# Weight tiles of blocks 2 and 3: turned by TensorE inside the products instead of by transposing transfers

## The chip, the cores and the metric

The kernel runs on one core of a Trainium2 chip. The metric is the device time of one execution, in microseconds.

## What is computed

A gated block of a Flamingo model: cross attention of 8 x 100 query rows to 8 x 722 context rows of width 2048, then a linear layer of 2048 x 2048 with 6-bit weights. Both are added to the residual stream through a tanh gate.

```python
def _L0_xattn_ref(query, key):
    a = jnp.einsum('bqd,bkd->bqk', query, key)
    e = jax.nn.softmax(a, axis=-1)
    return jnp.einsum('bqk,bkd->bqd', e, key)
...
    # dequantize: three int32 of a row hold four 6-bit values
    v0 = p[:, :, 0] & 63
    v1 = p[:, :, 0] >> 6 & 63
    v2 = p[:, :, 1] & 63
    v3 = p[:, :, 2] & 63
    ...
    w = (unpacked.astype(jnp.float32) - zero_point) * scale
    return jnp.einsum('bsk,nk->bsn', x, w) + bias
...
x = x + jnp.tanh(g_xattn[0]) * _L0_xattn_ref(_layernorm(x, axis=-1), ctx_4096)
x = x + jnp.tanh(g_ffn[0]) * _L0_ffn_ref(_layernorm(x, axis=-1), qweight, scale, zero_point, bias)
```

Shapes: x (8, 100, 2048), context (8, 722, 2048), packed weights (2048, 1536) of int32.

## The kernel before

The kernel is written without a scheduler: each engine has its own program, in the order of the text, and engines wait for each other through semaphores (`wait_ge`, `then_inc`).

Attention runs over the 8 batches. TensorE transposes rows and context, computes scores with a high and a low part of each number, and multiplies the probabilities with the context. After it each batch's rows are normalized and written to memory in between.

The linear layer takes the 800 rows as 7 row tiles (six of 128 and a tail of 32, `MT` = 7) and the 2048 output columns as 4 blocks of 512 (`NB` = 4). A product is one row tile with one block: 16 chunks of the inner dimension, each with a high and a low half of x, so 32 matmuls of 128x512 in fp16 (`multiply`, L898). The tail row tile is done with four strips of 32 columns side by side (`multiply_tail`, L911), which ScalarE copies out (`strips`, L500) and one more matmul folds (`add_strips`, L919). In a block TensorE does products 0 to 4, the tail, product 5, the fold. Results go round six PSUM banks, two called S and four called pv; j = nb * 7 + m numbers the products.

A block needs its weights with the inner dimension on the partitions. A weight tile n holds 128 of the output columns (4 tiles per block, n = 0 to 15, `RT` = 4) and comes to be in these steps:
- SyncE loads the packed rows, 768 KB (`load_w`, L282). It does so for tile n + 2 after it has sent the result of the product beside which tile n is unpacked.
- VectorE unpacks it into fp16 numbers with a bias of 1024 + 32 (`unpack`, L636 to L641), in five instructions; the last one raises `s_u`. Two buffers take turns.
- Tiles 0 to 7 are then transposed by TensorE, 16 transposes of 128x128 into two PSUM banks T0 and T1 (`weights`, L871), inside the last attention products and those of block 0, and ScalarE evicts the two banks into WT while it takes the bias off (`copied`, L431).
- Tiles 8 to 15 (blocks 2 and 3) go another way (`weights_dma`). ScalarE converts the unpacked tile into a buffer `wn` in xa (L489) and issues a transposing transfer from there into WT (L493). Tile (nb + 1) * 4 + m is unpacked and sent at product m of block nb, for m = 0 to 3 and nb = 1 and 2.

```python
def w_tiles_after(nb, m):
    return [(nb + 1) * RT + m] if nb >= 1 and nb + 1 < NB and m < RT else []
```

WT has two halves that alternate between blocks. At the first product of blocks 2 and 3 TensorE waits for the four transfers (`s_wt`).

VectorE's program for blocks 1 to 3 is, per product j: unpack the tile if there is one, prepare product j + 1 (`before`, L665 and L668), and finish product j (`after`, L676 and L679), which waits for `s_y`, the end of that product on TensorE. So a tile is unpacked right after the product before has been finished. At the head of a block, products 5 and 6 (the fold) of the block before have been finished just ahead.

SyncE, per product: send the result (L335), load a residual tile (L301), load a weight tile (L282).

Of the kernel before, what the change touches and what calls it, by code (L numbers as in the profile page):

```python
# [7 lines left out]
F16 = mybir.dt.float16  # L8
# [3 lines left out]
ACT = mybir.ActivationFunctionType  # L12
# [7 lines left out]
def flamingo_block(nc, x, ctx_in, g_xattn, g_ffn, qweight, wscale, wzero, wbias, out):  # L20
# [7 lines left out]
    P = 128  # L28
# [26 lines left out]
    with ExitStack() as stack:  # L55
# [6 lines left out]
        def sem(name):  # L62
            return stack.enter_context(nc.semaphore(name))
# [34 lines left out]
        def region(par, t, n=1):  # L98
# [3 lines left out]
        unp = [region(0, 2)[:, k * 1024:(k + 1) * 1024].bitcast(U16).rearrange("p (j g) -> p j g", j=4) for k in range(2)]  # L102
        WT = [region(0, 3, 2).bitcast(F16).rearrange("p (c n) -> p c n", c=CH),
              region(1, 2, 2).bitcast(F16).rearrange("p (c n) -> p c n", c=CH)]
        wn = [xa[:, k * 1024:(k + 1) * 1024].bitcast(F16) for k in range(2)]
        parts = E[:, :, :].rearrange("p g k -> p (g k)")[:, 0:512]
        scB, bB, cB = (extra[:, 2 + k, :] for k in range(3))
        xrow = [xa, extra[:, 5, :]]
# [63 lines left out]
        s_fold = sem("s_fold")  # L172
        s_strips = sem("s_strips")
        s_parts = sem("s_parts")
        s_wn = sem("s_wn")
        s_wt = [sem(f"s_wt{k}") for k in range(RT)]
        s_y = sem("s_y")
        s_acc = sem("s_acc")
        s_e1 = sem("s_e1")
# [37 lines left out]
        fill("W", RT + 2, 2)  # L217
        fill("x", 5, 4)
        fill("x", 6, 1)
        fill("W", RT + 3, 2)  # L220

        def bank(kind, i, f):

# [202 lines left out]
        def _(act):  # L426
# [53 lines left out]
                    copied("W", n, f, WT[nb % 2][:, 8 * f:8 * f + 8, rt * P:(rt + 1) * P],  # L480
                           lambda t: t[:, :].bitcast(F16).rearrange("p (c n) -> p c n", n=P), bias=-float(BIAS16))

            def weights_dma(n):

                nb, rt = divmod(n, RT)
                if n >= 2 * RT + 2:
                    act.wait_ge(s_wt[(n - 2) % RT], 16 * ((n - 2) // RT - 1))
                act.wait_ge(s_u, n + 1)
                act.activation(wn[n % 2], unp[n % 2].rearrange("p j g -> p (j g)").bitcast(F16), ACT.Copy,  # L489
                               bias=-float(BIAS16)).then_inc(s_wn, 1)  # L490
                act.wait_ge(s_y, (nb - 1) * MT)
                act.wait_ge(s_wn, n - 2 * RT + 1)
                act.dma_start_transpose(WT[nb % 2][:, :, rt * P:(rt + 1) * P], wn[n % 2]).then_inc(s_wt[rt], 16)  # L493

            def strips(nb):

                if nb >= 1:
# [38 lines left out]
            for nb in range(1, NB):  # L536
                for m in range(MT):
                    if m == MT - 2:
                        strips(nb)
                    for n in w_tiles_after(nb, m):  # L540
                        weights_dma(n)

        @block.vector
        def _(dve):
# [80 lines left out]
            def unpack(n):  # L625

                dve.wait_ge(s_w[n % 2], 16 * (n // 2) + 16)
                if n == 0:
                    dve.wait_ge(s_pvt, (LAST - 1) * (NT - 1) + 3)
                if 2 <= n < 2 * RT + 2:  # L630
                    k, u = bank("W", n - 2, 1)
                    dve.wait_ge(s_turned[k], u + 1)
                elif n >= 2 * RT + 2:
                    dve.wait_ge(s_wn, n - 2 - 2 * RT + 1)
                p = wraw[n % 2].bitcast(U16).rearrange("p (g w h) -> p g w h", w=3, h=2)
                dve.tensor_scalar(unp[n % 2][:, 1, :], p[:, :, 0, 0], 6, 63, ALU.logical_shift_right,  # L636
                                  ALU.bitwise_and).then_inc(s_u1, 1)
                for j, w in ((0, 0), (2, 1), (3, 2)):
                    dve.tensor_scalar(unp[n % 2][:, j, :], p[:, :, w, 0], 63, 0x6400, ALU.bitwise_and, ALU.bitwise_or)
                dve.wait_ge(s_u1, n + 1)  # L640
                dve.tensor_scalar(unp[n % 2][:, 1, :], unp[n % 2][:, 1, :], 0x6400, None, ALU.bitwise_or).then_inc(s_u, 1)  # L641
# [136 lines left out]
        def _(pe):  # L778
# [9 lines left out]
            def written(kind, i, f):  # L788

                k, u = bank(kind, i, f)  # L790
                pe.wait_ge(s_free[k], u + 1)
# [83 lines left out]
            def multiply(nb, m, between={}):  # L875
                j = nb * MT + m
                r = MROWS[m]
                if m == 0:
                    for f in range(2):
                        if nb < 2:  # L880
                            written("W", nb * RT + RT - 1, f)
                    if nb >= 2:
                        for k in range(RT):
                            pe.wait_ge(s_wt[k], 16 * (nb - 1))
                if nb == 0:
                    for f in (2, 3):
                        written("x", m, f)
                if j < 2:
                    pe.wait_ge(s_exp, B)
                elif j < NA:  # L890
                    pe.wait_ge(s_x1, LAST * NCH + j - 1)
                else:
                    pe.wait_ge(s_mul, j - NA + 1)
                for c in range(CH):
                    if c in between:
                        between[c]()
                    for h in range(2):
                        last = pe.matmul(ACC[j % NA][0:r, :], xT[m][:, h, c, :], WT[nb % 2][:, c, :],  # L898
                                         start=(c == 0 and h == 0), stop=(c == CH - 1 and h == 1))
                last.then_inc(s_y, 1)  # L900
# [45 lines left out]
            for nb in range(1, NB):  # L946
                for m in range(MT):
                    if m == MT - 2:
                        multiply_tail(nb)
                    if m < MT - 1:  # L950
                        multiply(nb, m)
                    else:
                        add_strips(nb)

# [21 lines left out]
```

## Time and profile before

| what | us |
|---|---|
| median of two runs | 627.29 |
| these runs | 625.57, 629.01 |
| the profiled execution | 623.67 |
| its span, first to last instruction | 621.9 |
| TensorE busy | 597.2 (96%) |
| VectorE busy | 393.3 (63%) |
| ScalarE busy | 195.2 (31%) |

The durations below come from the profiled execution. Busy shares of TensorE are modelled from its pipelined matmuls. PE is TensorE, PEld its weight loads, DVE is VectorE, ACT is ScalarE, SP is SyncE; a q behind a name means the engine's queue, which issues transfers. PEclk is the granted TensorE clock as a share of 2.4 GHz. The linear layer's block 1 starts at 484.40 us and the kernel ends at 621.9.

### The profile page before, as it was taken

What the parts mean: (1) busy time and instruction counts of PE and PEld (TensorE: products, weight loads), DVE (VectorE), ACT (ScalarE), POOL (GpSimd) and SP (SyncE); (2) the same over time, 40 slices, a digit from 0 to 9 for tenths busy, and PEclk for the clock granted to TensorE, in tenths of its full rate; (3) what the DMA queues carried; (4) which work ended last, traced back from release to release, by engine and by line L of the source; (5) the groups of instructions that cost most, each with busy time, mean ns of one, the idle gap of its engine ahead of it and who ended that gap; (6) DMA issues with size and microseconds to landing.
All of it is one profiled execution on the core that took longest, in us unless ns stands there. A gap on an engine that the chain in (4) does not pass through costs nothing.

```text
span 621.9 us, 8165 instructions
## 1 busy us (share of the span) xinstructions
PE 597.2 (96%) x3240; PEld 385.5 (62%) x3240; DVE 393.3 (63%) x690; ACT 195.2 (31%) x391; POOL 56.4 (9%) x147
## 2 busy tenths in 40 slices
PE   2968999999999999999999999999999999999997
PEld 2967955965974984884794795545655444444442
DVE  4655645685675775766667668778675663773533
ACT  2525523522531541450451453323232130220000
POOL 2010010013013003004004002021000000000000
PEclk9978999999999999999999999999999999999999
DMA  7999868229709918916930664979552796693311
GB/s 234 280 265 242 264 202 268 89 75 321 198 27 306 215 47 278 271 45 222 229 142 8 201 290 126 267 258 221 194 153 60 207 276 176 158 217 84 100 52 39
DMA packets 42361, 113.65 MB, mean 183 GB/s; under 512 B 21250, under 2 KB 21250, under 8 KB 32986
## 3 DMA queue, kind: packets, MB, share of 16 engines
q1 hardware_dynamic: 21716, 85.18, 45.6%
q0 software_dynamic: 3968, 23.76, 12.9%
q10 hardware_dynamic: 16640, 4.20, 4.4%
q8 instruction: 26, 0.43, 0.3%
q14 instruction: 11, 0.09, 0.1%
HBM read 89.26 MB, written 19.66 MB: 175 GB/s over the span
## 4 chain that ended last, share of the span: by engine, by line
PE 92%; DMA 4%; DVE 2%; ACT 1%; issue 0%; POOL 0%; SPq 0%; DVEq 0%; POOLq 0%
PE pv L847 27%; PE pv L898 18%; PE S L828 13%; PE T L785 10%; PE S L898 9%; PE S L830 7%; PE pv L785 6%; DMA xa<-in_x 4%; PE T L871 1%; PE S L911 1%; PE pv L911 1%; DVE stats L549 1%; ACT pT L458 0%; DVE qT L685 0%; PE S L919 0%
## 5 line engine op out<-in xcount | busy, mean ns | idle before, releaser
L847 PE MATMUL pv<-raw,pT 128*100 128x512 f32 (+1 forms) x384 | 170.5, 594 | 2.5 <-ACT pT L459 2.5
L828 PE MATMUL S<-khi,qT 128*100 128x362 f32 x512 | 143.5, 362 | 1.8 <-ACT khi L444 1.8
L847 PEld LDWEIGHTS pv<-raw,pT 128*100 128x100 f32 (+1 forms) x384 | 61.8, 167 | 88.9 <-issue 85.1
L898 PE MATMUL pv<-raw 128*128 128x512 f16 x448 | 98.5, 379 | 0.0
L830 PE MATMUL S<-klo,qT 128*100 128x362 f32 x256 | 86.2, 337 | 5.0 <-DVE klo L695 5.0
L695 DVE TENSOR_TENSOR klo<-T,khi 128x361 fp32r<-128x361 f32 x128 | 67.6, 533 | 32.7 <-ACT khi L444 32.1
L695 DVE TENSOR_TENSOR klo<-pv,khi 128x361 fp32r<-128x361 f32 x128 | 67.6, 533 | 30.7 <-ACT khi L444 30.5
L444 ACT ACTIVATE khi<-T 128x361 fp32r<-128x361 f32 x128 | 59.8, 473 | 65.1 <-PE T L785 64.9
L898 PEld LDWEIGHTS pv<-raw 128*128 128x128 f16 x448 | 43.6, 98 | 52.5 <-issue 1.7
L444 ACT ACTIVATE khi<-pv 128x361 fp32r<-128x361 f32 x128 | 59.9, 475 | 39.3 <-PE pv L785 39.0
L828 PEld LDWEIGHTS S<-khi,qT 128*100 128x100 f32 x512 | 70.0, 171 | 2.1 <-ACT E L451 2.0
L785 PE MATMUL T<-ident,raw 128*128 128x128 f32 (+1 forms) x432 | 68.1, 274 | 0.3 <-DVE qT L685 0.3
L785 PEld LDWEIGHTS T<-ident,raw 128*128 128x128 f32 (+1 forms) x432 | 57.7, 152 | 8.5 <-issue 4.7
L785 PE MATMUL pv<-ident,raw 128*128 128x128 f32 (+1 forms) x384 | 60.7, 271 | 0.0
L785 PEld LDWEIGHTS pv<-ident,raw 128*128 128x128 f32 (+1 forms) x384 | 49.9, 143 | 3.5 <-DVE qT L685 0.3
L437 ACT ACTIVATE qT<-T 128x400 fp32r<-128x400 f32 x28 | 12.7, 501 | 110.6 <-PE T L785 110.6
L830 PEld LDWEIGHTS S<-klo,qT 128*100 128x100 f32 x256 | 43.0, 168 | 6.8 <-DVE klo L695 6.4
L898 PE MATMUL S<-raw 128*128 128x512 f16 x192 | 42.6, 379 | 0.0
L685 DVE TENSOR_TENSOR qT<-T,qT 128x400 fp32r<-128x400 f32 x28 | 14.9, 570 | 42.2 <-ACT qT L437 42.1
L785 PEld LDWEIGHTS T<-ident,xa 100*128 100x128 f32 (+2 forms) x176 | 20.4, 170 | 20.4 <-issue 19.8
L898 PEld LDWEIGHTS S<-raw 128*128 128x128 f16 x192 | 18.7, 98 | 22.9 <-issue 1.4
L785 PE MATMUL T<-ident,xa 100*128 100x100 f32 (+2 forms) x176 | 21.5, 267 | 11.1 <-DVE xa L564 11.1
(83 smaller groups left out, 468.4 us busy)
## 6 DMA issues: line engine op xcount, KB each, us to landing
raw<-in_ctx SPq DMA_DIRECT2D x28, 1024.0 KB, 15.6
raw<-in_L_ffn_qweight SPq DMA_DIRECT2D x16, 768.0 KB, 7.1
raw<-in_ctx SPq DMA_DIRECT2D x14, 840.0 KB, 16.9
x_scratch<-xres POOLq DMA_DIRECT2D x8, 800.0 KB, 14.0
rows_scratch<-rows POOLq DMA_DIRECT2D x8, 800.0 KB, 12.8
raw<-x_scratch SPq DMA_DIRECT2D x24, 256.0 KB, 4.5
out_y<-raw SPq DMA_DIRECT2D x24, 256.0 KB, 2.5
xres<-in_x POOLq DMA_DIRECT2D x7, 800.0 KB, 8.7
```

The costliest lines, as they stand in the source:

```text
L437: act.activation(qT[:, 0, 4 * f:4 * f + 4, :], T[k][:, 0:4 * R].rearrange("p (c r) -> p c r", r=R), ACT.Copy).then_inc(s_qhi, 1)
L444: act.activation(khi[:, (b * 2 * CH + f) % RING, 0:GW], T[k][:, 0:GW], ACT.Copy).then_inc(s_khi, 1)
L549: dve.bn_stats(stats[0:R, k, c, :], src[0:R, c * 512:(c + 1) * 512]).then_inc(s_stat[k], 1)
L685: dve.tensor_tensor(qT[:, 1, 4 * f:4 * f + 4, :], T[k][:, 0:4 * R].rearrange("p (c r) -> p c r", r=R), qT[:, 0, 4 * f:4 * f + 4, :].bitcas ...
L695: dve.tensor_tensor(klo[:, slot, 0:GW], T[k][:, 0:GW], khi[:, slot, 0:GW].bitcast(F32), ALU.subtract).then_inc(s_free[k], 1)
L785: last = pe.transpose(dst(T[k]), src, ident[0:n, 0:n])
L828: pe.matmul(S[0:R, g, 0:MW], qT[:, h, c, :], khi[:, slot, :], start=(c == 0 and h == 0), stop=False)
L830: last = pe.matmul(S[0:R, g, 0:MW], qT[:, 0, c, :], klo[:, slot, :], start=False, stop=(c == CH - 1))
L847: last = pe.matmul(pv[n][0:R, :], pT[0:ROWS[t], t, :], raw[0:ROWS[t], b % 3, t, n * 512:(n + 1) * 512], start=(t == 0), stop=(t == NT - 1))
L871: last = pe.transpose(T[k][:, :].bitcast(F16)[:, (c % 8) * P:(c % 8 + 1) * P], unp[n % 2][:, q, gb * P:(gb + 1) * P].bitcast(F16), ident16 ...
L898: last = pe.matmul(ACC[j % NA][0:r, :], xT[m][:, h, c, :], WT[nb % 2][:, c, :], start=(c == 0 and h == 0), stop=(c == CH - 1 and h == 1))
L911: last = pe.matmul(ACC[j % NA][32 * k:32 * k + TAIL, :], xT[MT - 1][:, h, c + k, :], WT[nb % 2][:, c + k, :], start=(c == 0 and h == 0), s ...
```

## The change

All tiles go the way of tiles 0 to 7. `weights_dma`, the buffer `wn` and the semaphores of the transfers are gone. TensorE transposes tile (nb + 1) * 4 + m inside product m of block nb, after 16 of its 32 matmuls (c = 8), and waits there for `s_u`; ScalarE evicts it in two halves. VectorE's unpack waits for the transposes of tile n - 2 where it waited for the conversion. VectorE's and SyncE's order does not change.

```diff
--- before.py
+++ after.py
@@ -102,7 +102,6 @@
         unp = [region(0, 2)[:, k * 1024:(k + 1) * 1024].bitcast(U16).rearrange("p (j g) -> p j g", j=4) for k in range(2)]
         WT = [region(0, 3, 2).bitcast(F16).rearrange("p (c n) -> p c n", c=CH),
               region(1, 2, 2).bitcast(F16).rearrange("p (c n) -> p c n", c=CH)]
-        wn = [xa[:, k * 1024:(k + 1) * 1024].bitcast(F16) for k in range(2)]
         parts = E[:, :, :].rearrange("p g k -> p (g k)")[:, 0:512]
         scB, bB, cB = (extra[:, 2 + k, :] for k in range(3))
         xrow = [xa, extra[:, 5, :]]
@@ -172,8 +171,6 @@
         s_fold = sem("s_fold")
         s_strips = sem("s_strips")
         s_parts = sem("s_parts")
-        s_wn = sem("s_wn")
-        s_wt = [sem(f"s_wt{k}") for k in range(RT)]
         s_y = sem("s_y")
         s_acc = sem("s_acc")
         s_e1 = sem("s_e1")
@@ -217,7 +214,8 @@
         fill("W", RT + 2, 2)
         fill("x", 5, 4)
         fill("x", 6, 1)
-        fill("W", RT + 3, 2)
+        for n in range(RT + 3, NB * RT):
+            fill("W", n, 2)
 
         def bank(kind, i, f):
 
@@ -480,18 +478,6 @@
                     copied("W", n, f, WT[nb % 2][:, 8 * f:8 * f + 8, rt * P:(rt + 1) * P],
                            lambda t: t[:, :].bitcast(F16).rearrange("p (c n) -> p c n", n=P), bias=-float(BIAS16))
 
-            def weights_dma(n):
-
-                nb, rt = divmod(n, RT)
-                if n >= 2 * RT + 2:
-                    act.wait_ge(s_wt[(n - 2) % RT], 16 * ((n - 2) // RT - 1))
-                act.wait_ge(s_u, n + 1)
-                act.activation(wn[n % 2], unp[n % 2].rearrange("p j g -> p (j g)").bitcast(F16), ACT.Copy,
-                               bias=-float(BIAS16)).then_inc(s_wn, 1)
-                act.wait_ge(s_y, (nb - 1) * MT)
-                act.wait_ge(s_wn, n - 2 * RT + 1)
-                act.dma_start_transpose(WT[nb % 2][:, :, rt * P:(rt + 1) * P], wn[n % 2]).then_inc(s_wt[rt], 16)
-
             def strips(nb):
 
                 if nb >= 1:
@@ -538,7 +524,7 @@
                     if m == MT - 2:
                         strips(nb)
                     for n in w_tiles_after(nb, m):
-                        weights_dma(n)
+                        weights(n)
 
         @block.vector
         def _(dve):
@@ -627,11 +613,9 @@
                 dve.wait_ge(s_w[n % 2], 16 * (n // 2) + 16)
                 if n == 0:
                     dve.wait_ge(s_pvt, (LAST - 1) * (NT - 1) + 3)
-                if 2 <= n < 2 * RT + 2:
+                if n >= 2:
                     k, u = bank("W", n - 2, 1)
                     dve.wait_ge(s_turned[k], u + 1)
-                elif n >= 2 * RT + 2:
-                    dve.wait_ge(s_wn, n - 2 - 2 * RT + 1)
                 p = wraw[n % 2].bitcast(U16).rearrange("p (g w h) -> p g w h", w=3, h=2)
                 dve.tensor_scalar(unp[n % 2][:, 1, :], p[:, :, 0, 0], 6, 63, ALU.logical_shift_right,
                                   ALU.bitwise_and).then_inc(s_u1, 1)
@@ -877,11 +861,7 @@
                 r = MROWS[m]
                 if m == 0:
                     for f in range(2):
-                        if nb < 2:
-                            written("W", nb * RT + RT - 1, f)
-                    if nb >= 2:
-                        for k in range(RT):
-                            pe.wait_ge(s_wt[k], 16 * (nb - 1))
+                        written("W", nb * RT + RT - 1, f)
                 if nb == 0:
                     for f in (2, 3):
                         written("x", m, f)
@@ -948,7 +928,7 @@
                     if m == MT - 2:
                         multiply_tail(nb)
                     if m < MT - 1:
-                        multiply(nb, m)
+                        multiply(nb, m, {8: lambda: weights(n) for n in w_tiles_after(nb, m)})
                     else:
                         add_strips(nb)
```

On TensorE, from the last fold of block 0 on, before (S and pv0 to pv3 are the banks of products, L898 the matmuls of a full product):

```order
L919 MATMUL S<-E,fold 32x512
L898 MATMUL S<-raw 128x512 x32
L898 MATMUL pv0<-raw 128x512 x32
L898 MATMUL pv1<-raw 128x512 x32
L898 MATMUL pv2<-raw 128x512 x32
L898 MATMUL pv3<-raw 128x512 x32
```

and now, at the same place (the same lines are L899 and L878, the transposes L855):

```order
L899 MATMUL S<-E,fold 32x512
L878 MATMUL S<-raw 128x512 x16
L855 MATMUL T0<-ident16,raw 128x128 x8
L855 MATMUL T1<-ident16,raw 128x128 x8
L878 MATMUL S<-raw 128x512 x16
L878 MATMUL pv0<-raw 128x512 x16
L855 MATMUL T0<-ident16,raw 128x128 x8
L855 MATMUL T1<-ident16,raw 128x128 x8
L878 MATMUL pv0<-raw 128x512 x16
L878 MATMUL pv1<-raw 128x512 x16
```

The first four products of blocks 1 and 2 are each cut in two, with the 16 transposes of one weight tile between the halves.

On ScalarE, from the tail rows and the strips of block 0 on, before (L431 evictions, L489 conversions, L493 transfers):

```order
L475 ACTIVATE xT_tail<-T 128x512
L500 ACTIVATE E<-S 128x512
L431 ACTIVATE raw<-T 128x8x128 x2
L489 ACTIVATE xa<-raw 128x2048
L493 DMA_TRANSPOSE raw<-xa 128x16x128
```

and now (L473 tail rows, L486 strips, L429 evictions):

```order
L473 ACTIVATE xT_tail<-T 128x512
L486 ACTIVATE E<-S 128x512
L429 ACTIVATE raw<-T 128x8x128 x10
L486 ACTIVATE E<-S 128x512
L429 ACTIVATE raw<-T 128x8x128 x8
```

The last two rows of before stand there four times in a row, and after the next strips four times again. Each of these pairs has become two evictions: eight more in the row of ten, and the eight of the last row.

## Rows read from the trace of the kernel before

**Rows 1.** Windows of blocks 1, 2, 3: us; PE, PEld, DVE, ACT, POOL busy; PEclk, DMA, GB/s

```profile
484.40:528.90 44.50, 44.50 (x228) 19.54 (x228) 26.49 (x49) 8.24 (x5) 0.00 (x0) 1.00 0.82 216
528.90:573.40 44.50, 44.50 (x228) 19.54 (x228) 26.65 (x49) 8.24 (x5) 0.00 (x0) 1.00 0.67 157
573.40:617.90 44.50, 44.48 (x227) 19.48 (x226) 19.05 (x29) 0.60 (x1) 0.00 (x0) 1.00 0.21 63
```

**Rows 2.** Timeline of TensorE, blocks 0 to 2: start us, us, engine, line, what

```profile
478.99 1.06 PE L871 MATMUL T<-ident,raw 128*128 128x128 f16 x16
479.88 3.62 PE L898 MATMUL pv<-raw,xres 128*128 128x512 f16 x16
...
484.40 7.08 PE L898 MATMUL S<-raw 128*128 128x512 f16 x32
491.32 27.79 PE L898 MATMUL pv<-raw 128*128 128x512 f16 x128
...
528.87 27.80 PE L898 MATMUL pv<-raw 128*128 128x512 f16 x128
```

**Rows 3.** Timeline of ScalarE, the last transposing transfer that block 1 issues

```profile
513.55 2.28 ACTq L493 DMA_TRANSPOSE raw<-xa  x1
```

**Rows 4.** That transfer's line, 513 to 517: time from issue to landing

```profile
DMA to landing us min/median/max: 9.3/9.3/9.3
```

**Rows 5.** Timeline of VectorE: unpacks of tile 8 and of tile 13

```profile
487.64 0.49 DVE L636 TENSOR_SCALAR raw<-raw 128x512 uint16<-128x512 uint16 x1
...
489.31 0.27 DVE L641 TENSOR_SCALAR raw<-raw 128x512 uint16<-128x512 uint16 x1
...
536.06 0.69 DVE L676 TENSOR_TENSOR raw<-pv,raw 128x512 f32<-128x512 f32 x1 [0.64 <-PE pv L898]
...
539.05 0.29 DVE L641 TENSOR_SCALAR raw<-raw 128x512 uint16<-128x512 uint16 x1
```

**Rows 6.** Timeline of ScalarE and TensorE: restart after a wait for the probabilities

```profile
402.75 0.25 ACT L459 ACTIVATE pT<-T 105x100 f32<-105x100 f32 x1
...
403.05 3.68 PE L847 MATMUL pv<-raw,pT 128*100 128x512 f32 x8 [0.31 <-ACT pT L459]
...
407.45 3.63 PE L847 MATMUL pv<-raw,pT 128*100 128x512 f32 x8
```

**Rows 7.** Groups by line, 475.5 to 483.4 (tile 7): xcount, busy us, mean ns

```profile
L431 ACT ACTIVATE raw<-T 128x1024 f16<-128x1024 f16 x2 | 1.9, 1020 | 3.4 <-PE T L871 3.4
...
L871 PE MATMUL T<-ident,raw 128*128 128x128 f16 x16 | 1.1, 219 | 0.0
L871 PEld LDWEIGHTS T<-ident,raw 128*128 128x128 f16 x16 | 1.0, 98 | 0.2
```

**Rows 8.** Timeline of SyncE's queue after product 0 of block 1

```profile
493.04 0.34 SPq L335 DMA_DIRECT2D out_y<-raw  x1
...
494.37 2.15 SPq L282 DMA_DIRECT2D raw<-in_L_ffn_qweight  x1
```

**Rows 9.** Weight loads, issue to landing: 479:481 (tile 8), 494:503 (10, 11), 539:546 (14, 15)

```profile
DMA to landing us min/median/max: 5.9/5.9/5.9
...
DMA to landing us min/median/max: 7.8/8.1/8.3
...
DMA to landing us min/median/max: 7.1/7.1/7.1
```

**Rows 10.** DMA queues, 465 to 622: the transposing queue; packets, MB, share of 16 engines

```profile
q10 hardware_dynamic: 16640, 4.20, 17.3%
```

**Rows 11.** Timeline of TensorE early in attention, batches 0 and 1

```profile
52.16 1.01 PE L785 MATMUL pv<-ident,raw 128*128 128x128 f32 x6
54.99 0.90 PE L828 MATMUL S<-khi,qT 128*100 128x362 f32 x2 [1.82 <-ACT khi L444]
```

**Rows 12.** Windows around that wait, columns as in rows 1

```profile
52.00:56.00 4.00, 2.18 (x13) 1.49 (x11) 2.52 (x6) 2.49 (x7) 0.12 (x1) 0.85 0.97 227
56.00:60.00 4.00, 4.00 (x24) 3.83 (x23) 2.12 (x5) 1.43 (x4) 0.00 (x0) 0.72 0.95 205
```

## The prediction

> **What bounds the kernel now.** I read the windows by block first. The last quarter of the kernel is the quantized layer: four blocks of 512 output columns. In blocks 1 and 2 TensorE is busy 44.50 us of 44.50, and in block 3 44.48 [rows 1]. Blocks 1 and 2 are where the eight weight tiles of the change are made ready, block 3 has none left to prepare, and all three take the same time. So the transposing transfers cost TensorE nothing that can be seen, and its own instruction stream sets the pace. The timeline of TensorE shows that stream: products of 32 matmuls, 6.92 us each (484.40 to 491.32), and where it is not transposing or folding it starts the next without a gap [rows 2]. Before the end of a block nothing waits for the transposed tiles: the last transposing transfer of block 1 is issued at 513.55 [rows 3] and lands 9.3 us later, at 522.9 [rows 4]; block 2 starts at 528.87 [rows 2]. There are 6.0 us of slack, and more for block 2. VectorE and ScalarE are far from full here (26.5 and 8.2 of 44.5 us [rows 1]), but when they deliver now matters.
>
> **What the change does to TensorE.** Eight tiles get 16 transposes each, placed after 16 of a product's 32 matmuls. The same piece exists once in the kernel before: tile 7 is turned in the middle of a product of block 0. There the 16 transposes start at 478.99 and the next matmul starts at 479.88: 0.89 us for 16, 55.6 ns each, and the matmuls around keep their pitch [rows 2]. 8 x 0.89 = 7.1 us, all on the path, since TensorE has no idle time in these blocks to lay it in.
> The Trainium skill has a dearer price (TensorE: Matmul & The Clock Gate, section Back-to-back issue gap): in a stream of weight loads and matmuls, about 81 ns per matmul of 128 columns; by that the 128 transposes would be an estimated 10.4 us and the total 3.3 us more. The trace has 55.6 ns for the same instructions at the same place and decides.
>
> **What it does to waiting.** Before, a late unpack delayed only ScalarE and a transfer with slack. Now TensorE waits in the middle of a product until VectorE has unpacked the tile, and all its later matmuls are queued behind that wait. VectorE's order is unchanged: finish product j-1 (two instructions), unpack tile n, prepare j+1, then finish j. The question is whether unpack n ends before TensorE gets to matmul 16 of product j.
> - Tiles 9, 10, 11, 13, 14, 15. The pattern is clean for tile 13: its product starts at 528.87 + 6.92 = 535.79; VectorE finishes the product before from 536.06, then unpacks, and the last instruction of that ends at 539.05 + 0.29 = 539.34 [rows 5]: 3.55 us into the product. Matmul 16 is due at 6.92 / 2 = 3.46 us. So the tile is 0.09 us late, each time, since VectorE's start hangs on the end of the product before.
> - Tiles 8 and 12, at the heads of blocks 1 and 2. Here VectorE has two products to finish (the last full one, held back by the tail, and the tail), and the unpack of tile 8 starts at 487.64 and ends at 489.31 + 0.27 = 489.58 [rows 5]. Matmul 16 is due at 484.40 + 3.46 = 487.86: 1.72 us late. For tile 12 it is the same (two products finished first, and the fold before it).
> - What restarting costs. The nearest case: TensorE waits for ScalarE's copy of the first probabilities, which ends at 402.75 + 0.25 = 403.00; it starts at 403.05, and these 8 matmuls take 3.68 us against 3.63 for the next 8 [rows 6]: 0.10 us in all. If a weight load of the tile (98 ns [rows 7]) lies bare as well it is 0.20. I take 0.15.
> So 2 x (1.72 + 0.15) + 6 x (0.09 + 0.15) = 3.7 + 1.4 = 5.2 us. The bounds: with no restart cost 4.0, with twice mine 6.4.
>
> **ScalarE and the banks.** One conversion per tile becomes two evictions of 1.02 us each, as for tile 7 [rows 7]; the two banks have 7 us from tile to tile, and no product reads the tile before the next block. The finishing of products uses six other banks. Nothing. That hides as long as ScalarE needs under 7 us per tile; without that cover it would be 2 us per tile.
>
> **The loads of the packed tiles.** Tiles 10, 11, 14 and 15 are loaded one product ahead: when VectorE has finished product j, SyncE sends the result, loads a residual tile and then issues the load, 1.33 us after the first of these (493.04 to 494.37 for tile 10 [rows 8]), and the unpack wants it when the next product is finished. With a product now 6.92 + 0.89 + 0.24 = 8.05 us long, the transfer has 8.05 - 1.33 = 6.7 us. Before, those of tiles 10 and 11 took 7.8 and 8.3 us with transposing transfers beside them, and those of 14 and 15 7.1 each; the load of tile 8, before any of these transfers, took 5.9 [rows 9]. The transposing queue took 17.3% of the DMA engines over 157 us: 27 us for eight, 3.4 us each [rows 10], and that goes away. So I take 5.9 and no wait. Bound: with nothing gained, 1.1 + 1.6 + 0.4 + 0.4 = 3.5 us.
> By the Trainium skill (Advanced Engine Details and Errata, section X-Bar Transpose (TRN2)) transposing DMAs are as fast as plain ones, 350 to 400 GB/s: an estimated 1.4 us for the 0.52 MB of one tile, not 3.4. Then the loads would land after an estimated 6.4 to 6.9 us, which is at the edge. The row, 3.4, decides here.
>
> **The sum.** 7.1 + 5.2 + 0 = 12.3 us. The profiled execution of before took 623.67 us (span 621.9), so by its own count 636.0. It is 3.6 us under the median of the other two, 627.29, to which I add the term: **639.6 us**, 2.0% more (1.96). About 2% is also what a measurement of this kernel can tell from no change, so the forecast sits on that bound.
>
> **Rivals.**
> - The clock falls in the long waits (slower). Early in the kernel TensorE transposes until 52.16 + 1.01 = 53.17, waits 1.82 us and starts again at 54.99 [rows 11]; the granted clock is 0.85 of full on the mean of 52 to 56 and 0.72 on that of 56 to 60 [rows 12], so it spent part of both at its lower level, 1.2 GHz. That is a wait as long as mine of 1.87. The loss is 4 x 0.15 + 4 x 0.28 = 1.7 us. For it: the length, and that transposes follow my wait. Against it: full products stand ahead of the wait, and what preceded the fall was transposes alone. Price: 1.7 us once or 3.4 twice; 627.3 + 12.3 + 3.4 = 643.0.
> - The loads come late (slower). Their place is the unpack of tiles 10, 11, 14, 15; it decides from a landing time of 6.7 us. With the whole 3.5 us: 627.3 + 12.3 + 3.5 = 643.1. For it the times of 7.1 to 8.3 [rows 9], against it what leaves the queues [rows 10].
> - The waits don't open. If the unpack is early enough, or the end of a product is seen sooner than I read, only the 7.1 us of work stay: 634.4. Against it: VectorE's starts and ends [rows 5] come from the same dependency.
> - Transposes overlap nothing: each costs its duration, 219 ns [rows 7], and not 55.6: 128 x 219 ns = 28.0 us, with the waits 33.2, 660.5. The spacing of 55.6 ns [rows 2] nearly excludes it. The 81 ns of the Trainium skill's page named above belong to this case as well, with an estimated 642.9.
> - Not slower. The two other executions are 3.6 us longer than the profiled one. If the transposing transfers land late in them, TensorE waits at the head of block 2 for the last, and the change takes that wait away. The place is 528.87, the price is landing time less 15.3 us (528.87 - 513.55). To give back 12.3 us it would have to be 27.6 us, three times the 9.3 seen [rows 4]: then 627.3 or less. Even the whole 3.6 us would leave 636.0.
>
> **How the numbers follow.** Forecast 0.62; clock 0.17; late loads 0.10; no waits 0.08; transposes dear 0.02; not slower 0.01. The forecast's own range is 637.4 (no restart cost, and 1 us of scatter between executions) to 641.8 (twice the restart cost and the same scatter), and somewhat under half of it lies over 2% (639.8): 0.27. With the clock 0.15, the loads 0.09 and the dear transposes 0.02 that makes slower 0.53; within 2% 0.46; faster 0.01. The range takes in the case without waits below and the clock and load cases above: 634 to 645.
>
> **What would show it.** TensorE's windows of blocks 1 and 2 should be 44.5 + 3.6 + 2.6 = 50.7 us long instead of 44.5, block 3 unchanged. Between matmul 16 and the transposes there should be an idle time, put down to VectorE's line of the last unpack instruction, near 1.7 us at tiles 8 and 12 (0.16 us of each stall is shown as the end of the matmul before) and 0.1 to 0.2 us at the six others. The transposes should again be 0.89 us per 16. VectorE should not wait for the loads of tiles 10, 11, 14 and 15, and these should land in under 6.7 us. The granted clock should stay 1.00. The prediction is wrong if blocks 1 and 2 take under 48 us, if VectorE's idle time ends on a load, or if a clock of 0.50 appears after 470 us.

## The result, and the profile after

| | us |
|---|---|
| changed kernel, median of 11 runs | 635.04 (631.09 to 642.64) |
| kernel before, median of 10 runs beside it | 625.44 (620.53 to 639.81) |
| ratio | 1.016, 95% interval 1.0114 to 1.0205 |
| profiled execution of the changed kernel, its span | 632.16, 630.4 |

The change makes the kernel slower by 1.6%; the interval reaches just over 2%. The ratios here and below leave out slow executions, those more than 1.5% above the fastest of their kernel (here one of the 11 and two of the 10), which the medians include. The windows of blocks 1, 2 and 3 show where (columns as in rows 1):

```profile
481.34:531.59 50.25, 48.68 (x291) 22.75 (x291) 26.41 (x49) 8.35 (x9) 0.00 (x0) 1.00 0.50 149
531.59:581.85 50.26, 48.70 (x292) 22.81 (x291) 26.42 (x49) 8.35 (x9) 0.00 (x0) 1.00 0.35 97
581.85:626.32 44.47, 44.47 (x227) 19.50 (x226) 19.02 (x29) 0.60 (x1) 0.00 (x0) 1.00 0.21 63
```

Blocks 1 and 2 have grown from 44.5 to 50.25 us each, and TensorE is now idle for 1.6 us in each of them; block 3 is unchanged at 44.47 us (the table below has it for both kernels, counted in the same way). The DMA engines are busy for 0.50 and 0.35 of the blocks, down from 0.82 and 0.67. The granted clock is 1.00. The timeline of TensorE through the first two products of block 1:

```profile
481.34 3.63 PE L878 MATMUL S<-raw 128*128 128x512 f16 x16
486.54 1.07 PE L855 MATMUL T<-ident,raw 128*128 128x128 f16 x16 [1.57 <-DVE raw L625]
487.44 3.62 PE L878 MATMUL S<-raw 128*128 128x512 f16 x16
490.89 3.62 PE L878 MATMUL pv<-raw 128*128 128x512 f16 x16
494.50 1.07 PE L855 MATMUL T<-ident,raw 128*128 128x128 f16 x16
495.40 7.07 PE L878 MATMUL pv<-raw 128*128 128x512 f16 x32
```

The transposes start at 486.54 and the next matmul at 487.44: 0.90 us for 16. Matmul 16 of the first product was due at 481.34 + 3.46 = 484.80, so tile 8 costs 1.74 us of waiting, of which the row shows 1.57. At tile 9 it was due at 494.35 and came at 494.50: 0.15 us, too short to be shown as idle. VectorE's timeline says what TensorE waited for:

```profile
486.20 0.27 DVE L625 TENSOR_SCALAR raw<-raw 128x512 uint16<-128x512 uint16 x1
...
491.16 0.69 DVE L660 TENSOR_TENSOR raw<-S,raw 128x512 f32<-128x512 f32 x1 [3.29 <-PE S L878]
...
494.15 0.29 DVE L625 TENSOR_SCALAR raw<-raw 128x512 uint16<-128x512 uint16 x1
```

The unpack of tile 8 ends at 486.47, 0.07 us before TensorE starts, and that of tile 9 at 494.44, 0.06 before. The list of TensorE's waits has, for the whole layer, one line for them, the two heads:

```profile
PE T L855 <- DVE raw L625: 3.1, 2, 1.6
```

The loads of tiles 10 and 11, then of 14 and 15, from issue to landing (stretches 493 to 502 and 543 to 552):

```profile
DMA to landing us min/median/max: 6.3/6.3/6.3
...
DMA to landing us min/median/max: 6.3/6.4/6.5
```

They needed 7.1 to 8.3 before [rows 9]. VectorE waited for weight loads five times in the kernel before, 10.2 us in all, and TensorE did not feel it:

```profile
DVE raw L636 <- DMA raw<-in_L_ffn_qweight: 10.2, 5, 2.6
```

In the changed kernel it never waits for one in these blocks. SyncE issues the load of tile 10 sooner after the result as well, 0.85 us (492.61 to 493.46) where it was 1.33 [rows 8]. The 1.33 was not typical of the kernel before, though: for tile 11 it was 0.87 us (500.30 to 501.17), for tile 14 1.62 (537.50 to 539.12).

```profile
492.61 0.34 SPq L333 DMA_DIRECT2D out_y<-raw  x1
...
493.46 0.44 SPq L280 DMA_DIRECT2D raw<-in_L_ffn_qweight  x1
```

So each part of the cost is in the trace: 8 x 0.90 us of transposes, 2 x 1.74 and 6 x 0.155 us of waits, 11.6 us together. From the first matmul of the layer to its last fold the kernel before takes 188.42 us and the changed one 199.99: 11.57 more, 1.85% of 625.4. That difference is free of what happens in attention, where executions differ by much more (below), and it is the measure for the experiments. The table has the times from the first matmul of the layer to the start of the first fold, and between the starts of the folds that follow (us), each row from one profiled execution; e1 to e10 are the experiments below:

| kernel | to first fold | block 1 | block 2 | block 3 | whole layer | against before |
|---|---|---|---|---|---|---|
| before | 55.02 | 44.46 | 44.47 | 44.47 | 188.42 | |
| changed | 55.01 | 50.25 | 50.26 | 44.47 | 199.99 | +11.57 |
| turns later (e1) | 55.01 | 48.43 | 48.04 | 44.47 | 195.95 | +7.53 |
| turns first (e2) | 55.01 | 70.01 | 69.16 | 44.47 | 238.65 | +50.23 |
| transfers beside (e3) | 55.02 | 50.83 | 51.12 | 44.47 | 201.44 | +13.02 |
| half of the change (e4) | 55.02 | 50.25 | 44.47 | 44.47 | 194.21 | +5.79 |
| turned twice (e5) | 55.02 | 53.83 | 53.83 | 44.47 | 207.15 | +18.73 |
| wait alone, with transfers (e7) | 55.02 | 48.48 | 49.37 | 44.47 | 197.34 | +8.92 |
| wait alone, without (e8) | 55.01 | 47.11 | 47.78 | 44.47 | 194.37 | +5.95 |
| unpack first (e9) | 55.01 | 56.17 | 53.22 | 44.47 | 208.87 | +20.45 |
| three more by transfer (e6) | 52.33 | 44.47 | 44.47 | 44.47 | 185.74 | -2.68 |
| four more by transfer (e10) | 61.97 | 44.47 | 44.47 | 44.46 | 195.37 | +6.95 |

### The profile page after: what moved, and what is told of

Its sections match the earlier page's. It is cut to its first block, busy times and chain, and to the rows that moved or that the text cites. A ratio compares the mean times of both kernels' runs of the same rounds, so it can differ in the third digit from the quotient of the medians.

```text
span 630.4 us, 8413 instructions
## 1 busy us (share of the span) xinstructions
PE 603.0 (96%) x3368; PEld 388.9 (62%) x3368; DVE 392.2 (62%) x690; ACT 195.5 (31%) x399; POOL 56.4 (9%) x147
## 4 chain that ended last, share of the span: by engine, by line
PE 83%; DMA 7%; DVE 7%; POOL 1%; issue 1%; ACT 1%; SPq 0%; DVEq 0%; POOLq 0%
PE pv L831 20%; PE pv L878 17%; PE S L812 12%; PE T L769 9%; PE S L878 8%; PE S L814 7%; PE pv L769 6%; DMA xa<-in_x 4%; DMA xres<-in_x 3%; PE T L855 2%; DVE stats L535 2%; DVE xres L573 1%; DVE rows L584 1%; DVE raw L660 1%; PE S L891 1%
## 5 line engine op out<-in xcount | busy, mean ns | idle before, releaser
L812 PE MATMUL S<-khi,qT 128*100 128x362 f32 x512 | 141.7, 358 | 1.8 <-ACT khi L442 1.8
L878 PE MATMUL pv<-raw 128*128 128x512 f16 x448 | 99.7, 379 | 0.0
L878 PEld LDWEIGHTS pv<-raw 128*128 128x128 f16 x448 | 43.2, 98 | 50.9 <-issue 1.7
L429 ACT ACTIVATE raw<-T 128x1024 f16<-128x1024 f16 x32 | 31.0, 1021 | 87.0 <-PE T L855 87.0
L878 PE MATMUL S<-raw 128*128 128x512 f16 x192 | 42.8, 379 | 0.0
L660 DVE TENSOR_TENSOR raw<-pv,raw 128x512 f32<-128x512 f32 (+1 forms) x18 | 12.4, 688 | 47.1 <-PE pv L878 47.1
```

The source lines that it names most:

```text
L429: act.activation(dst, src(T[k]), ACT.Copy, **how).then_inc(s_free[k], 1)
L660: dve.tensor_tensor(o[0:r, :], ACC[j % NA][0:r, :], scB[0:r, cols], ALU.mult).then_inc(s_mul, 1)
L812: pe.matmul(S[0:R, g, 0:MW], qT[:, h, c, :], khi[:, slot, :], start=(c == 0 and h == 0), stop=False)
```

## The experiments

### The waits taken away: turns later in the product (e1)

```diff
-                        multiply(nb, m, {8: lambda: weights(n) for n in w_tiles_after(nb, m)})
+                        multiply(nb, m, {13 if m == 0 else 9: lambda: weights(n) for n in w_tiles_after(nb, m)})
```

> The changed kernel with the transposes later in the product: after 26 of the 32 matmuls for tiles 8 and 12, after 18 for the six others. Theory (the cost is 16 transposes per tile plus a wait until VectorE has unpacked): head tiles are 1.74 us late at matmul 16, that is 8.1 matmuls of 0.216 us, the others 0.16 us, under one matmul; both are covered now, so no idle time of TensorE ends on the unpack, and blocks 1 and 2 take 44.47 + 4 x 0.90 = 48.1 us each instead of 50.25. The kernel is 4.3 us faster than the changed one and 7.2 slower than the one before (1.2%). Rival (the extra is not the wait but something that comes with the transposes, such as the evictions or the banks): the blocks stay near 50.2.

Measured: 631.83 us against 624.52 for the kernel before, ratio 1.0126, interval 1.0084 to 1.0167. TensorE in block 1:

```profile
482.15 5.79 PE L878 MATMUL S<-raw 128*128 128x512 f16 x26
487.77 1.06 PE L855 MATMUL T<-ident,raw 128*128 128x128 f16 x16
488.67 1.46 PE L878 MATMUL S<-raw 128*128 128x512 f16 x6
...
494.23 1.07 PE L855 MATMUL T<-ident,raw 128*128 128x128 f16 x16 [0.22 <-DVE raw L625]
```

The wait at the head is gone; the transposes follow matmul 25 at full pace. Block 2 takes 48.04 us (48.1 expected). Block 1 has 0.4 us more, one wait at tile 9: its load is issued at 486.33, when VectorE has finished the fold of block 0, and the product ahead of its unpack has become shorter by the wait that is gone, so VectorE's timeline now has 0.57 us of waiting for that load:

```profile
492.22 0.51 DVE L620 TENSOR_SCALAR raw<-raw 128x512 uint16<-128x512 uint16 x1 [0.57 <-DMA raw<-in_L_ffn_qweight]
```

So of the 11.57 us, 4.0 were waits that another place of the turns avoids, and what remains, 7.53, is the transposes (7.2) and this one wait. The evictions cost nothing.

### Each tile's share: half of the change (e4), and double work (e5)

The edit against the kernel before, in part:

```diff
-        fill("W", RT + 3, 2)
+        for n in range(RT + 3, 12):
+            fill("W", n, 2)
...
+        DMA_FROM = 12
...
-                        weights_dma(n)
+                        (weights if n < DMA_FROM else weights_dma)(n)
...
-                        multiply(nb, m)
+                        multiply(nb, m, {8: lambda: weights(n) for n in w_tiles_after(nb, m) if n < DMA_FROM})
```

> Half of the change: block 2's tiles (8 to 11) are turned by TensorE, block 3's (12 to 15) by conversion and transposing transfer as before. Theory (each tile costs its own transposes and its own wait in the block where it is turned): block 1 takes 50.25 us, block 2 44.5. Rival (part of the cost comes from a common cause, such as one semaphore chain through the whole layer): block 2 over 45.

Its folds on TensorE:

```profile
533.06 1.04 PE L928 MATMUL S<-E,fold 128*32 128x512 f32 x2
...
577.53 1.04 PE L928 MATMUL pv<-E,fold 128*32 128x512 f32 x2
```

Block 1 is 50.25 us, as in the changed kernel, and block 2 is 44.47, as before. The cost is paid in the block whose products carry the transposes, and nothing of it goes over to the next.

For the double work (e5):

```diff
-                    for c in range(8 * f, 8 * f + 8):
+                    for c in [*range(8 * f, 8 * f + 8)] * (2 if n >= 2 * RT else 1):
```

> The changed kernel with each of the tiles 8 to 15 transposed twice over into the same banks, 32 transposes instead of 16. Theory (TensorE's work is on the path in full, the waits don't depend on it): 4 x 0.90 = 3.6 us more per block, 53.9 us, with the same idle times of 1.57 us at tiles 8 and 12. Rival (part of the transposes hides in the waits): under 3.6.

```profile
495.54 1.96 PE L855 MATMUL T<-ident,raw 128*128 128x128 f16 x32 [1.57 <-DVE raw L625]
497.34 3.62 PE L878 MATMUL S<-raw 128*128 128x512 f16 x16
```

32 transposes take 1.80 us (495.54 to 497.34), 56 ns each again, and both blocks 53.83 us, 3.58 more than with 16. The idle time at the head is the same 1.57. Work and wait add up; nothing hides in the other.

### The clock: turns first (e2)

```diff
-                        multiply(nb, m, {8: lambda: weights(n) for n in w_tiles_after(nb, m)})
+                        multiply(nb, m, {0: lambda: weights(n) for n in w_tiles_after(nb, m)})
```

> The changed kernel with all eight turns at the start of their product, so that the waits are long. Theory of waits alone at full clock: 3.6 us for each of tiles 9, 10, 11, 13, 14, 15 and 5.2 us for tiles 8 and 12; a block takes 44.47 + 3.6 + 5.2 + 3 x 3.6 = 64.1 us. Rival (clock): such waits let the granted clock fall to 0.50, as the wait of 1.82 us early in the kernel did, and each fall loses up to 1.7 us: up to 71 us for a block, with rows of clock under 1.00 in it. It also tells from what length of wait the clock rival would have counted here.

One run, 671.63 us; the blocks took 70.01 and 69.16 us. TensorE's timeline in block 1, then the windows around the first wait (columns as in rows 1):

```profile
487.53 1.86 PE L855 MATMUL T<-ident,raw 128*128 128x128 f16 x16 [5.32 <-DVE raw L625]
...
514.43 1.05 PE L855 MATMUL T<-ident,raw 128*128 128x128 f16 x16 [3.45 <-issue]
515.32 7.07 PE L878 MATMUL pv<-raw 128*128 128x512 f16 x32
```

```profile
484.00:486.00 2.00, 0.00 (x0) 0.00 (x0) 1.97 (x5) 0.00 (x0) 0.00 (x0) 0.91 0.67 192
486.00:488.00 2.00, 0.47 (x5) 0.50 (x6) 1.97 (x6) 0.00 (x0) 0.00 (x0) 0.50 0.65 107
...
490.00:492.00 2.00, 2.00 (x6) 0.73 (x5) 0.00 (x0) 0.52 (x1) 0.00 (x0) 0.50 0.50 205
492.00:494.00 2.00, 2.00 (x9) 0.83 (x8) 0.00 (x0) 0.00 (x0) 0.00 (x0) 0.88 0.00 0
```

The clock rival is real in this form. Within the idle time of 5.32 us the granted clock falls to 0.50 (1.2 GHz; the mean of 484 to 486 is 0.91) and stays there until after 492, and the 16 transposes take 1.66 us (487.53 to 489.19) where they took 0.90. Of the eight waits six brought such a stretch on. At the two heads the clock fell before TensorE started again; at the four others only afterwards, during the transposes or the matmuls behind them (0.68 for 502 to 504, where the transposes of 501.33 still ran at full pace). Two waits, those that end at 514.43 and in block 2 at 596.68, brought none, with the same 3.45 us of idle time. The sum of waits at full clock is 64.1 us a block; the 5.9 and 5.1 us above it, over six falls, are 1.8 us each on average. In the changed kernel, with 1.57 us idle, no fall occurs.

### The loads: transfers put back beside (e3), and the wait alone with them (e7) and without (e8)

The edit, in part (only ScalarE's program changes):

```diff
                     for n in w_tiles_after(nb, m):
+                        if n >= 2 * RT + 2:
+                            act.wait_ge(s_side[n % 2], 16 * ((n - 2 * RT) // 2))
+                        act.wait_ge(s_u, n + 1)
+                        act.dma_start_transpose(xa[:, (n % 2) * 1024:(n % 2 + 1) * 1024].bitcast(F16).rearrange("p (c n) -> p c n", c=CH),
+                                                qT[:, :, :, :].bitcast(F32).rearrange("p h c r -> p (h c r)")[:, 0:1024].bitcast(F16)).then_inc(s_side[n % 2], 16)
                         weights(n)
```

> The changed kernel with eight transposing transfers of the old size beside it, out of and into memory that nobody uses in blocks 1 and 2, issued when each tile is unpacked. Theory (loads and transposing transfers share the DMA engines): the loads of tiles 10, 11, 14 and 15 land after 7.1 to 8.3 us instead of 6.3 to 6.5, against 6.7 us that they have; VectorE waits for them and TensorE for VectorE, block 1 takes up to 50.25 + 2.7 = 53.0 us and block 2 up to 51.0. Rival (the loads had room): the landing times rise but the blocks stay at 50.25. Second rival (the transfers slow TensorE's own matmuls): the matmul spacing rises over 0.216 us.

The loads issued at 486 to 496 (tiles 9 and 10) and at 545 to 555 (14 and 15), and what VectorE waited for a load over the layer:

```profile
DMA to landing us min/median/max: 6.6/7.1/7.5
...
DMA to landing us min/median/max: 6.5/7.2/7.8
```

```profile
DVE raw L628 <- DMA raw<-in_L_ffn_qweight: 1.2, 2, 0.7
```

Two loads came late, by 1.2 us together, and the blocks took 0.58 and 0.86 us more than in the changed kernel: for the first block much less than the bound of 2.7 us, for the second about as much as its 0.8. The late ones were those of tiles 9 (7.5 us) and 15 (7.8); tiles 10, 11 and 14, of which the expectation had 7.1 to 8.3 us, landed after 6.5 to 6.6. TensorE's matmuls kept their 0.216 us: the second rival is out. So in this run transfers beside the transposes cost 1.4 us more, and the change saves that much by taking them away.

The wait alone, with the transfers of the kernel before (e7):

```diff
-                        multiply(nb, m)
+                        multiply(nb, m, {8: lambda: pe.wait_ge(s_u, n + 1) for n in w_tiles_after(nb, m)})
```

> The kernel before, with its conversions and transposing transfers, in which TensorE only waits for the unpack at the same place in the middle of the product and transposes nothing. Theory (VectorE's unpack, and behind it the load, now time TensorE): the product is 6.92 us, so a load has 6.92 + 0.15 - 1.33 = 5.7 us, and beside transposing transfers it needs 7.1 to 8.3; waits of 1.7 for the head tile, 0.16 for the next, and 1.5 to 2.7 for each of the last two; block 1 about 51.3 us, block 2 about 49.4. Rival (only the unpack counts): 44.47 + 1.74 + 3 x 0.16 = 46.7 for both.

```profile
484.94 3.63 PE L898 MATMUL S<-raw 128*128 128x512 f16 x16 [1.57 <-DVE raw L641]
...
493.20 14.14 PE L898 MATMUL pv<-raw 128*128 128x512 f16 x64 [1.19 <-DVE raw L641]
507.94 10.53 PE L898 MATMUL pv<-raw 128*128 128x512 f16 x48 [0.59 <-DVE raw L641]
...
550.24 10.05 PE L898 MATMUL pv<-raw 128*128 128x512 f16 x45 [2.66 <-DVE raw L641]
```

A wait that transposes nothing costs 8.92 us in the kernel before. Block 1 is 48.48 us and not 51.3: the loads of tiles 10 and 11 landed after 6.5 and 6.7 us here, not 7.8 and 8.3, and that of tile 9, which the expectation left out, after 7.3, which makes the wait of 1.19. Block 2 is 49.37 as expected, but its parts are not: one wait of 2.66 us at tile 14, whose load took 8.8 us, and none shown at tile 15, where two of about 1.5 were expected. That the sum agrees is luck. The longest idle time is 2.66 us. The window in it and the next:

```profile
548.00:550.00 2.00, 0.00 (x0) 0.00 (x0) 1.74 (x5) 0.00 (x0) 0.00 (x0) 1.00 1.25 182
550.00:552.00 2.00, 1.76 (x9) 0.82 (x10) 1.53 (x3) 1.73 (x1) 0.00 (x0) 1.00 1.11 426
```

The clock stays at 1.00 through it.

The wait alone, without transfers (e8):

> The changed kernel without the transposes of tiles 8 to 15 and without their evictions (this leaves out part of the computation: blocks 2 and 3 multiply with the weights of blocks 0 and 1), but with TensorE's waits for the unpack. There are no transposing transfers. Theory: the waits alone, 44.47 + 1.74 + 3 x 0.16 = 46.7 us per block, plus what the loads are late: they land after 6.3 us and have 5.7, so 0.6 more for two tiles, 47.9. Rival (loads land quickly without transposes around): 46.7. Together with the kernel of the wait alone beside transfers it tells what removing the transfers gave back.

It differs from the changed kernel in that, for tiles 8 to 15, `multiply` gets only the wait, ScalarE evicts nothing, and nobody waits for transposes or evictions. TensorE:

```profile
489.93 3.63 PE L877 MATMUL S<-raw 128*128 128x512 f16 x16 [1.57 <-DVE raw L623]
...
504.47 17.60 PE L877 MATMUL pv<-raw 128*128 128x512 f16 x80 [0.40 <-DVE raw L623]
...
552.25 10.70 PE L877 MATMUL pv<-raw 128*128 128x512 f16 x48 [1.07 <-DVE raw L623]
```

Waits without transfers: 47.11 and 47.78 us, between the two expectations, with a product that is now too short for the load: the load of tile 10 is issued at 495.96 and wanted 6.2 us later, not 5.7 as expected, and those of tiles 10 and 14 took 6.5 and 7.2. Against the kernel with transfers the blocks are 1.37 and 1.59 us shorter. In the changed kernel the transposes lengthen the product to 7.96 us, and that hides the load of 6.3 to 6.5.

### VectorE's order: unpack before finishing (e9)

```diff
-            for j in range(3, MT):
-                before(j + 1)
+            for j in range(3, NB * MT):
+                if j + 1 < NB * MT:
+                    before(j + 1)
+                    for n in w_tiles_after(*divmod(j + 1, MT)):
+                        unpack(n)
                 after(j)
-            for nb in range(1, NB):
-                for m in range(MT):
-                    j = nb * MT + m
-                    for n in w_tiles_after(nb, m):
-                        unpack(n)
-                    if j + 1 < NB * MT:
-                        before(j + 1)
-                    after(j)
```

> The changed kernel with the turns where they are, but VectorE unpacks a tile before it finishes the product ahead of it, not after. Theory (the waits come from VectorE's order, above all at the heads of blocks where two products are finished first): the waits of 1.57 us at tiles 8 and 12 go, blocks 1 and 2 take 48.1 us. What may be late next is the load: issued 1.33 us after a product is finished, 6.4 us to land, 1.9 us of unpack, against 11.3 us from the start of one product to matmul 16 of the next: about 0.1 us late, so up to 48.4. Rival (TensorE's own end of the wait sets it): 50.25 stays.

TensorE's idle time at the heads fell from 1.57 to 0.29 us, as VectorE's order would have it, but the load, expected 0.1 us late, became the next period. The blocks took 56.17 and 53.22 us, 4.4 us a block more than the changed kernel on average. VectorE, TensorE and SyncE's queue in block 1, and the last turn of block 2:

```profile
497.47 0.50 DVE L620 TENSOR_SCALAR raw<-raw 128x512 uint16<-128x512 uint16 x1 [5.24 <-DMA raw<-in_L_ffn_qweight]
...
499.30 0.69 DVE L660 TENSOR_TENSOR raw<-S,raw 128x512 f32<-128x512 f32 x1
...
501.60 0.45 SPq L280 DMA_DIRECT2D raw<-in_L_ffn_qweight  x1
508.07 0.50 DVE L620 TENSOR_SCALAR raw<-raw 128x512 uint16<-128x512 uint16 x1 [5.97 <-DMA raw<-in_L_ffn_qweight]
...
510.04 1.22 PE L850 MATMUL T<-ident,raw 128*128 128x128 f16 x16 [2.62 <-DVE raw L625]
511.05 8.64 PE L873 MATMUL pv<-raw 128*128 128x512 f16 x32
...
572.23 1.89 PE L850 MATMUL T<-ident,raw 128*128 128x128 f16 x16 [2.49 <-DVE raw L625]
```

The unpack waits for its load at the head of VectorE's queue (5.24 and 5.97 us), the finishing of a product stands behind it, and SyncE issues the next load only when that product is finished. Load, unpack, finish and issue have become one loop: 497.47 to 508.07 is 10.6 us a turn, where a product with its transposes needs 7.8. The expectation had counted the load from the end of the product and not from the end of the unpack that now stands ahead of it.

The clock has a part in it too. Behind the waits of 2.62 and 2.49 us the granted clock fell (it is 0.70 on the mean of 510 to 512 and 0.72 on that of 512 to 516): 32 matmuls took 8.64 us instead of 7.07, and the 16 transposes of 572.23 took 1.89 instead of 1.07. In block 1 the loop took the fall in, as its next turn is again 10.6 us (508.07 to 518.67); in block 2 it came at the last tile and made 1.7 of the 3.0 us.

### The other way: more tiles by transfer (e6, e10)

If TensorE's stream is the time, turning fewer tiles should help. Tiles 5 to 7 go by conversion and transfer, with the buffer `rows` for `wn`:

```diff
-            weights(RT + 1)
+            weights_dma(RT + 1)
             rows_hi(4, 1)
-            weights(RT + 2)
+            weights_dma(RT + 2)
...
-            multiply(0, 3, {8: lambda: weights(RT + 2)})
+            multiply(0, 3)
```

> The kernel before, taken the other way: tiles 5, 6 and 7 also go by conversion and transposing transfer (staged in the rows buffer, which is free by then), so TensorE turns only tiles 0 to 4. Theory (TensorE's stream is the time and the transfers are free while they land before the block): 3 x 0.90 = 2.7 us less than before, 0.4%, all of it between 445 us and the start of block 1. Rival (the transfers come late or delay the row and weight loads that run then): TensorE waits at the start of block 1 or for rows of row tiles 5 and 6, and the gain is eaten; no difference or slower.

```profile
434.54 3.62 PE L905 MATMUL S<-raw 128*128 128x512 f16 x16
...
486.87 1.05 PE L926 MATMUL S<-E,fold 128*32 128x512 f32 x2
```

From the start of the layer to the first fold 52.33 us instead of 55.02, 2.69 less, and the blocks as before. The timed runs give 623.55 us against 624.52, ratio 0.9962, interval 0.9921 to 1.0003. That agrees with 0.4% and by itself does not quite exclude no gain; the trace shows the gain in its place. Of the versions tried it has the shortest layer.

> The kernel before with tiles 4 to 7, all of block 1, by conversion and transposing transfer. Theory: 4 x 0.90 = 3.6 us less than before from the start of the layer to the last fold (184.8 instead of 188.4), one more turn saved than with tiles 5 to 7 (185.7). Rival (ScalarE now has four conversions and four issues of up to 4 us among the copies of the rows, and tile 7's transfer is issued only some 10 us before block 1): a wait of TensorE in block 0 or at the start of block 1, and the result is no better than that with three tiles.

Here the rival won: 630.71 us, ratio 1.0127 (1.004 to 1.0213), and 195.37 us for the layer against 184.8 expected. TensorE, then ScalarE and its queue:

```profile
474.40 1.98 PE L794 MATMUL T<-ident,raw 128*128 128x128 f32 x8 [7.67 <-DVE xres L626]
```

```profile
458.20 6.69 ACTq L501 DMA_TRANSPOSE raw<-rows  x1
...
466.12 1.91 ACT L494 ACTIVATE rows<-raw 128x2048 f16<-128x2048 f16 x1 [8.00 <-DMA raw<-rows]
468.11 4.81 ACTq L501 DMA_TRANSPOSE raw<-rows  x1
473.02 1.09 ACT L472 ACTIVATE xres<-T 128x512 f16<-128x512 f32 x2 [5.00 <-issue]
```

ScalarE spends 6.69 and 4.81 us on issuing, and before tile 6 it waits for the transfer of tile 4 to free its buffer; the copies of row tile 5 stand behind that. TensorE sits idle 7.67 us for them and then runs the next 8 transposes and 10 matmuls at the lower clock (the transposes in 1.98 us instead of 1.12), which adds 2.7 us: together nearly all of the 10.6 us above the 184.8 expected. With three tiles ScalarE's queue was held as well, for 4.78 us at once, and TensorE waited for nothing. So here a transfer costs nothing while its issuing engine has nothing behind it that TensorE will soon want.

## Why the prediction came out as it did

It forecast 639.6 us within 634 to 645, 2.0% slower; measured are 635.04 us and 1.6%. The mechanism holds: transposes on the path in full, and TensorE waiting for the unpack. Two of its sizes do not.

- The work, 8 x 0.89 = 7.1 us on the path: 8 x 0.90. The turns later in the product leave 7.53 us, double work adds 3.58 a block. The estimate of 81 ns a transpose from the Trainium skill's page (TensorE: Matmul & The Clock Gate, Back-to-back issue gap) does not fit here; 56 ns does.
- The lateness of the unpack, 1.72 us at a head and 0.09 elsewhere: 1.67 (486.47 against 484.80) and 0.09 (494.44 against 494.35).
- The term "what restarting costs", 0.15 us per wait, was mis-sized: 0.07 and 0.06. It makes 8 x 0.085 = 0.7 us, nearly all of the distance between 12.3 and 11.57.
- The term "the loads": landing taken as 5.9 us, measured 6.3 to 6.5. It changed nothing: 6.5 is under the 6.7 us that the forecast gave them, and they had 7.1, since the issue came 0.85 and not 1.33 us after the result (1.33 was read from one tile, and tile 11 of the same trace has 0.87). For a landing time alone, the estimate from the Trainium skill's page Advanced Engine Details and Errata (section X-Bar Transpose (TRN2)) of 6.4 to 6.9 came nearer than mine.
- ScalarE and the banks: nothing, as forecast.
- The base was off: the forecast added to 627.29 us, the median of two runs; ten give 625.44. With 11.57 that makes 637.0, and 10.0 us are what the ratio of 1.016 stands for; its interval, 7.1 to 12.8 us, holds the 11.57. So of the 4.6 us between 639.6 and 635.04 the base is 1.9, the restarts are 0.7, and 2.0 are the scatter of executions, which these medians don't resolve. The 635.04 lies under the forecast's own 637.4 to 641.8, and inside 634 to 645 only because that reaches down to the case without waits, which did not occur; that much is luck.
- The chances leaned to the wrong side: 0.53 went to over 2%, 0.26 of it from the clock, the loads and dear transposes, and none of these occurred. The clock rival's mechanism exists, and it rested on one wait of 1.82 us behind transposes [rows 11, 12]. The waits of 1.57 us in the changed kernel did not bring it on, nor did one of 2.66 us behind products (e7); but 2.62 and 2.49 us behind products did (e9). What sets these cases apart stays open, and so why the rival did not occur here.

## What to carry to other kernels

On an engine that has no idle time, work taken over from a transfer that nobody waits for costs its full duration, here 0.90 us a tile, and the question is rather what it waits for in its new place: 4 of 11.6 us went away by moving the turn a few matmuls on. A wait put on the engine that sets the pace makes its suppliers' order part of the pace: count for each of them the loop from issue to landing to use to the next issue, since one of those loops can be the next period, as the 10.6 us of e9 were. And compare executions from a common point behind the part that scatters.

## What the runs showed of the hardware that was not expected

- The start of the layer, up to which TensorE has the same matmuls in all twelve programs, came at 423.75 to 434.54 us in their profiles. TensorE's waits for VectorE's low parts early in attention were 3.2 us in the one with 423.75 and 7.7 us in the turned-twice kernel with 434.35. TensorE's busy time up to there also differs, 404.9 against 409.9 us, at a mean granted clock of 1.00 and 0.98. That scatter of 11 us is as large as the effect under study, which is why a ratio of medians needs many runs and the difference inside the layer, repeatable to 0.01 us, does not.
- Idle times of 3.45 us on TensorE were followed by the 1.2 GHz level in some cases and not in others, in one execution (e2), one of 2.66 us was not (e7), two of 2.62 and 2.49 us were (e9), and one of 1.82 us behind transposes was [rows 11, 12]. In four of the six cases of e2 the level fell only after TensorE had started again. The length of a wait alone does not tell.
- A transposing transfer of 0.5 MB issued by ScalarE held its queue for 1.3 to 6.7 us (e10).
